# Products of the identity with itself in TensorE's waits, at stage borders and at two places in the late networks

### What does this kernel compute?

```python
# layer i of 4; g_xattn, g_ffn are gates, put through tanh
x = x + tanh(g_xattn[i]) * xattn_i(layernorm(x), ctx)   # softmax attention in 0, 2, 3; a cosine form with an MLP in 1
x = x + tanh(g_ffn[i])   * ffn_i(layernorm(x))          # 0: routed SwiGLU (16 experts + shared), 1: quantised GELU MLP,
                                                        # 2: SwiGLU with 8 weighted experts, 3: ReLU with 8 experts
```

### What was edited?

A helper `idle` writes `n` products of the 128x128 identity with itself (float32) into a bank of PSUM whose content is not needed at that time. It is called at ten places in the code, for 318 products in all (the call ahead of the third preparation step runs twice). `pe_turn` uses the helper for the three products that it had before.

```diff
+    def idle(k, pe, b, n):
+        for _ in range(n):
+            pe.matmul(k.bank(b)[:, 0:P], k.ident[:], k.ident[:], start=True, stop=True)
...
 # network 0 (Swiglu.pe)
             for c in range(CH):
                 f.pe_up(pe, g, c)
+                if c == 2 and not has_prev:
+                    k.idle(pe, f.Y, 18)
                 if c >= 2:
                     f.pe_down(pe, g, c - 2)
...
+        k.idle(pe, f.G[0], 40)
         k.begin(pe, w.stage)
...
             for step in range(3):
+                if step == 2:
+                    k.idle(pe, f.G[0], 20)
                 f.pe_prepare(pe, g, step)
...
 # attention 1 (CosineAttention.pe)
+        k.idle(pe, f.SLOT[0], 64)
         k.begin(pe, f.stage)
         k.weights_in(pe, f.stage)
         context(k.first(f.stage))
         queries_input(k.first(f.stage))
         pe.wait_ge(k.s_prep, k.prepared(f.stage))
+        k.idle(pe, f.SLOT[0], 28)
         for what in ("k", "v", "q"):
             project(k.first(f.stage), 0, what)
         def mlp_last(g):
             N = g.n
+            k.idle(pe, f.SLOT[0], 36)
             mlp(g, 0)
...
 # network 1 (QuantFfn.pe)
         for g in (k.last(f.stage).prev(), k.last(f.stage)):
+            if g.u == 1:
+                k.idle(pe, f.Y[1], 20)
             k.ln_transpose(pe, g, k.order_f1(g.n), f.xn, f.TURN[g.u])
...
         k.over_groups(f.stage, lambda g, has_prev, has_next: up(g))
+        k.idle(pe, f.Y[1], 16)
         everywhere(1, s["max_h"], s["all_h"])
...
 # late part (Late.pe)
         a.pe_values(pe, w2, A, a.PV)
         pe.wait_ge(s["kT"], w2.G0 + 1)
+        k.idle(pe, a.SC[0], 30)
         a.pe_turn_x(pe, w2, A)
...
         for c in range(2, 8):
             f.pe_up(pe, A, c)
+            if c == 2:
+                k.idle(pe, f.Y, 26)
             f.pe_down(pe, A, c - 2)
```

More of the change, by code:

```diff
@@ L798, in pe_turn @@
         wait(pe, s["pT"], 2 * n - 1)
-        for _ in range(a.IDLE):
-            pe.matmul(k.bank(a.PT[0])[:, 0:P], k.ident[:], k.ident[:], start=True, stop=True)
+        k.idle(pe, a.PT[0], a.IDLE)
         pe.wait_ge(s["norm"], n + 1)
```

### Where does the old version spend its time?

One profiled execution on the slowest core, in us unless ns is written; L12 is line 12 of the kernel. 1 busy time (PEld: TensorE's weight loads), 2 busy tenths in 40 slices (PEclk: granted clock), 3 DMA queues, 4 the chain that ended last, 5 costly groups with the idle time before them and its releaser, 6 DMA issues.

```text
span 1989.9 us, 48540 instructions; the slowest of 8 cores (1976.7 to 1989.9 us)
## 1 busy us (share of the span) xinstructions
PE 1861.5 (94%) x19766; PEld 1447.7 (73%) x19766; DVE 1307.6 (66%) x3588; ACT 1110.2 (56%) x1660; POOL 631.0 (32%) x650
## 2 busy tenths in 40 slices
PE   6999999969999999699999999999999697879999
PEld 3666666648888888577777777777777545667798
DVE  3677777655666664576677677777776487856653
ACT  2555555534444443477777777777777483424421
POOL 3222222104454554422333333333332203734300
PEclk9999999979999999899999999999999897989899
DMA  7000000015554443000000000000000000021000
GB/s 209 10 9 12 9 9 9 3 37 119 105 109 89 87 98 74 10 8 5 5 5 5 5 5 5 5 5 5 5 2 1 22 0 26 2 107 63 2 7 6
DMA packets 33028, 64.58 MB, mean 32 GB/s; under 512 B 5465, under 2 KB 10184, under 8 KB 32296
## 3 DMA queue, kind: packets, MB, share of 16 engines
q1 hardware_dynamic: 31712, 61.11, 12.7%
q10 hardware_dynamic: 1096, 0.37, 0.1%
HBM read 60.39 MB, written 1.08 MB: 31 GB/s over the span
## 4 chain that ended last, share of the span: by engine, by line
PE 65%; DVE 6%; issue 3%; ACT 2%; POOL 2%; DMA 1%; DVEq 0%; SPq 0%; POOLq 0%; ACTq 0%
PE psum L1100 7%; PE psum L1599 6%; PE psum L1551 5%; PE psum L1553 4%; PE psum L1552 4%; PE psum L1078 3%; PE psum L1080 3%; PE psum L1565 3%; PE psum L1079 3%; PE psum L1580 3%; PE psum L1625 3%; PE psum L2424 3%; PE psum L1589 3%; PE psum L2178 3%; PE psum L1632 3%
## 5 line engine op out<-in xcount | busy, mean ns | idle before, releaser
L1856 POOL TENSOR_TENSOR sb_arena<-sb_arena 128x1024 f32<-128x1024 f32 x64 | 122.0, 1906 | 440.8 <-DVE sb_arena L1940 440.8
L1183 POOL TENSOR_TENSOR sb_arena<-sb_arena 128x512 f32<-128x512 f32 x128 | 165.2, 1300 | 175.1 <-DVE sb_arena L1297 121.2
L1928 DVE TENSOR_REDUCE sb_arena<-sb_arena 77x16 f32<-77x1024 f32 (+1 forms) x128 | 154.2, 1205 | 70.0 <-ACT sb_arena L1717 49.7
L1297 DVE TENSOR_TENSOR sb_arena<-sb_arena,psum 128x512 f32<-128x512 f32 x144 | 97.5, 685 | 142.4 <-PE psum L1080 91.0
L1551 PE MATMUL psum<-sb_rounded 128*77 128x512 f32 (+1 forms) x384 | 182.3, 475 | 3.9 <-DVE sb_rounded L1921 3.9
L540 ACT ACTIVATE sb_arena<-psum 77x1024 f32<-77x1024 f32 x128 | 131.0, 1024 | 92.4 <-PE psum L427 92.4
L1156 ACT ACTIVATE sb_arena<-psum 128x512 f32<-128x512 f32 x144 | 86.1, 598 | 167.7 <-PE psum L1080 164.5
L1100 PEld LDWEIGHTS psum<-sb_f_down,sb_arena 128*128 128x128 f32 x1152 | 150.0, 192 | 16.9 <-POOL sb_arena L1183 6.2
L1100 PE MATMUL psum<-sb_f_down,sb_arena 128*128 128x128 f32 x1152 | 152.9, 276 | 2.7 <-POOL sb_arena L1183 2.6
L235 POOL TENSOR_TENSOR sb_ln_ve<-sb_ln_mom,sb_eps 128x4 f32<-128x4 f32 x72 | 20.3, 282 | 421.7 <-DVE sb_ln_mom L229 421.6
L1552 PE MATMUL psum<-sb_rounded 128*77 128x512 f32 (+1 forms) x384 | 151.9, 396 | 0.0
(11 more groups left out here) (318 smaller groups left out, 4483.5 us busy)
## 6 DMA issues: line engine op xcount, KB each, us to landing
sb_arena<-f_spread SPq DMA_DIRECT2D x32, 1024.0 KB
sb_arena<-in_ctx_T_dram SPq DMA_DIRECT2D x16, 154.0 KB, 2.2
sb_arena<-in_ctx_tok_dram SPq DMA_DIRECT2D x16, 154.0 KB
sb_x<-in_x_dram SPq DMA_DIRECT2D x2, 1216.0 KB, 18.0
sb_x_wide<-f_spread SPq DMA_DIRECT2D x4, 512.0 KB, 5.8
sb_arena<-f_spread SPq DMA_DIRECT2D x4, 512.0 KB, 7.5
sb_x_wide<-in_f_w_dram SPq DMA_DIRECT2D x1, 2048.0 KB, 12.4
sb_x<-in_f_w_dram SPq DMA_DIRECT2D x4, 512.0 KB, 6.4
```

The costliest lines, as they stand in the source:

```text
L1183: pool.tensor_tensor(f.h[c % f.ring], f.prod[c % 2], f.spread[g.u][:, c, :], ALU.mult).then_inc(s["h"], 1)
L1856: pool.tensor_tensor(q, q, f.inv[1].unsqueeze(2).broadcast_to([P, HEADS, f.hd]), ALU.mult).then_inc(s["qn"], 1)
L1928: dve.tensor_reduce(f.ss[j][0:n], f.sq[j][0:n].rearrange("p (h d) -> p h d", h=HEADS), AX, ALU.add).then_inc(s["ss" + e], 1)
```

### How fast was the old version?

| | before |
|---|---|
| median of 3 runs | 1991.92 us (1991.71 to 2187.4) |
| the profiled execution | 1991.69 us |
| span of its slowest core (core 3) | 1989.9 us, others from 1976.7 us |
| TensorE busy | 1861.5 us (94% of the span) |
| VectorE, ScalarE, GpSimd busy | 1307.6, 1110.2, 631.0 us |
| mean granted TensorE clock of core 3 | 0.969 |
| TensorE's share of the chain that ended last | 65% |

### What happened to the run time?

Slower: a run takes 0.57% more time than it did.

| | before | after |
|---|---|---|
| median | 1992.35 us | 2003.33 us |
| ratio of after to before, 95% interval | | 1.0057 [1.0039, 1.0075] |
| the profiled execution: span of its slowest core | 1989.9 us | 2000.9 us (core 2) |
| TensorE busy (share of the span) | 1861.5 us (94%) | 1916.9 us (96%) |
| mean granted clock of the slowest core | 0.969 | 0.985 |

What follows compares the result with a forecast made beforehand. TensorE was taken to bound the kernel almost everywhere (94% busy). Cost of 26 to 27 us against savings of about 25, less 3 to 4 us of hidden overrun, gave 1989 us, range 1975 to 2001.

Steps and rivals of the forecast that it cites:

- these two borders: Entries of network 0 and attention 1: full clock behind the filled waits saves 5.7 us at the first, 2.3 at the second.
- the size of a product and the length of the waits: All ten places: one product takes 0.22 us at full clock, 0.43 at half; the waits sum to 45.5 us.
- the late attention about 8: Late attention: savings of about 8 us, the 15 us of products from 1672.7 to 1687.9 nearly halved.
- the forecast's fear that the products would not hold it at all: Late attention: new products may not hold the clock, 137 us against 45.5 of waits, about 2080 us; slower by over 2%: 0.03.
- some of the overrun is hidden: Where other engines have work of their own between two of TensorE's steps, 3 to 4 us come off.
- The 3.9 us ahead of attention 1's projections: Entry of attention 1: counted as one wait of 3.9 us among the waits that the new products sit in.
- the 36 products ahead of attention 1's last MLP: The network in attention 1: savings of 3.4 us from full clock, before the products' surplus over the wait.
- Network 1: Network 1: savings of 3.2 us from full clock, before the products' surplus over the wait.
- the gated network: Gated network in the late part: savings of 2.5 us from full clock, before the products' surplus over the wait.

### Why was the prediction wrong?

The change writes products of the identity into ten places where TensorE waits. The forecast was a near balance, some 26 us of cost against 25 of savings, less 3 to 4 us that other engines would hide: 1989 us, range 1975 to 2001. Measured were 2003.33 us, 1.0057 times before.

**The main cause.** At the entries of network 0 and of attention 1 the products last longer than the waits they were put in, and none of the surplus is hidden. Forty products ran 11.07 us where TensorE had waited 5.55, and 64 ran 14.46 us where it had waited 8.53. TensorE slipped 5.3 and 5.7 us there, net of what the full clock gave back. With the products at these two borders alone the kernel took 2004.99 us; with all but these it took 1992.96, against 1993.59 before in the same comparison. With 128 in place of 64 it took 2018.91 us, 15.6 us more than the change, for 64 products that take 14.3.

**Right: the size of a product and the length of the waits.** 0.22 us at full clock and 0.43 at half were forecast; 64 more took 14.3 us, 0.22 each. For these two borders the forecast's terms net to 3.9 us of loss (9.6 of surplus, 5.7 of savings) and 5.6 (7.9 and 2.3); measured 5.3, with 2.6 to 7.2 on single cores, and 5.7.

**Wrong, the step that failed most: "the late attention about 8" of savings.** The stretch of 20.5 us at half clock was taken to go to full, because the products bridge the long wait of 4.6 us ahead of it. They did, and the clock held through that wait (1.00 from 1662 to 1682 us on core 2), so the forecast's fear that the products would not hold it at all, at 2080 us, did not come true. Then it fell all the same, some 6.5 us after the products, behind waits of 0.69, 0.78 and 0.73 us. TensorE of the kernel after, core 2:

```profile
1682.71 1.13 PE L778 MATMUL psum<-sb_arena,sb_a_wq 128*128 128x512 f32 x2 [0.69 <-ACT sb_arena L843]
1684.62 0.79 PE L792 MATMUL psum<-sb_arena 32*128 32x308 f32 x4 [0.78 <-ACT sb_arena L847]
...
1686.42 0.44 PE L795 MATMUL psum<-sb_arena,sb_ident_b 128*128 128x308 bf16 x2
1687.59 1.15 PE L792 MATMUL psum<-sb_arena 32*128 32x308 f32 x4 [0.73 <-DVE sb_arena L936]
1688.67 0.69 PE L795 MATMUL psum<-sb_arena,sb_ident_b 128*128 128x308 bf16 x2
1689.16 1.48 PE L200 MATMUL psum<-sb_ident 128*128 128x128 f32 x6
1691.34 1.99 PE L809 MATMUL psum<-sb_ident,sb_arena 128*77 128x128 f32 x8 [0.69 <-POOL sb_arena L901]
```

L795 goes from 0.44 to 0.69 us: half clock, for 10.2 us. So about 2.5 us came back and not 8. Against them stand a surplus of 2.3 us and a new wait of 1.1 us for a preparation of VectorE: the last products of network 1 took 7.41 us where they had taken 8.75, and TensorE was there before VectorE had done it. It is this line of TensorE's waits in the kernel after (us in total, times, longest):

```profile
PE psum L764 <- DVE sb_arena L2479: 1.1, 1, 1.1
```

The forecast's terms had this place at 6 us of gain; it was 0.9 us of loss, 6.9 of the 14 us between forecast and measurement. The Trainium skill, "TensorE: Matmul & The Clock Gate", section "A second HAM failure mode: psum-queue depth-cycling", describes a kernel where TensorE idles briefly between groups of products and its clock swings between the two levels. By that reading, short waits count as well as long ones, and the trace agrees: on this core none of TensorE's waits in the 6.5 us before the fall is over 0.78 us. In a kernel with 190 products in place of 318, nine more in the three short waits kept the clock full on two of eight cores, and there the stretch gave back 5.1 and 5.2 us net. That is still not 8: TensorE's next wait, for GpSimd, was 1.91 us there and had been 0.79 us before. Why the clock fell on the other six, for 3.4 to 6.8 us, stays open.

**Wrong: "some of the overrun is hidden", 3 to 4 us.** None can be seen. At both borders the other engines' next step needs TensorE's transposes. At the entry of network 0 ScalarE started at 439.27 us, right behind the transposes of 438.55; at the entry of attention 1 VectorE, the releaser in the trace before, waited 1.21 us for ScalarE, which had been idle for 11.02 us until the transposes came. Behind each border TensorE is busy almost throughout, and its delay against the kernel before didn't change by more than 0.1 us from 500 to 803 us, nor by more than 0.2 from 850 to 1560.

**Unread in the sum: one gap can be two waits.** The 3.9 us ahead of attention 1's projections were taken as the wait of the 28 products. In a kernel where each of the ten places had only as many products as its wait holds (190 in all, 17 here), TensorE was idle for 3.70 us, until VectorE had rounded the weights, and then ran the 17, since they stood behind that wait; this border alone cost 4.2 us, and the ratio to before was 1.0009 [0.997, 1.0048]. With the 17 moved one line up, ahead of the wait, the border gained 1.2 us and the kernel took 1987.39 us, ratio to before 0.9961 [0.9936, 0.9987]. The Trainium skill, "TensorE: Matmul & The Clock Gate", section "Step-by-step: what each phase is for", has TensorE keep its products in program order, and that is what the two timelines show.

**Smaller terms.** By the forecast's terms the 36 products ahead of attention 1's last MLP should give 0.6 us and gave 0.2; with 23 in their place they gave 3.0. Network 1 should give 0.9 and gave 0.6, the gated network 0.7 and gave 1.0. Of the 13.9 us by which the median core's span grew in the profiled runs, 1.9 lie ahead of the first new product and 1.4 in the rest of the late part. Both are within the scatter of single cores and are not laid to the change.

### What carries over to other kernels?

In this kernel a product that only keeps TensorE's clock up was free for as long as the wait that it fills; beyond it, each one was a delay of the chain, and the stages that TensorE bounds gave none of it back. So size them below the wait by the timeline of the kernel without them, then look again: where what stands behind the products names no releaser, they last as long as the wait or longer, and the time at which its inputs were ready tells by how much. Put them ahead of every semaphore that makes up the gap, since a gap read as one wait may be two, and check the stretch behind them at the granted clock before booking its savings.

### What did the runs show of the hardware?

The granted clock can fall without a long wait. In the kernel after it fell at the start of the late attention on core 2 with no wait over 0.78 us in the 6.5 us before it, and stayed at half for 10.2 us although TensorE was busy for 15.12 of 18 us around it. On core 3 it fell behind the first two of these waits, of 0.69 and 0.78 us, and stayed at half for 13.7 us. Behind dense products it comes back soon: at the entry of network 0 it had fallen before the forty products began, and the stretch at half clock shrank from 27.3 to 6.8 us on core 2 (with one more of 3.4 us behind the router's second products). Through 28.75 us of products of the identity it stayed at 1.00 on all eight cores.
